# Reordered opening of an eight-expert attention stage, and five experts' key moves issued by another queue

## What was changed

The picks (nine short groups of DVE instructions for the overflow tiles) move from behind attend steps 0 to 8 of the start to behind one attend step in each of four rounds; the bias moves from tile 1's last maxima to tile 2's fourth; `select` moves two or three steps up and `norm` two steps down in the round; the pair of banks of expert 2's key projection is held longer in the planning; the high key parts of expert 2 move in the list, and the save of expert 1 with them; tile 0's maxima are moved by ACT's queue; the high key parts of experts 3 to 7 are moved by ACT's queue instead of SP's. `ATTEND_LAG` has the value that stood in the code.

```diff
+ATTEND_LAG = 2
...
+             2: [("select", n + 3)],
-             3: [("output", n - 2), ("output_taken", n - 2), ("norm", n - 1, 0), ("move_k_low", n + 2), ("gather_v", n + 1),
+             3: [("output", n - 2), ("output_taken", n - 2), ("move_k_low", n + 2), ("gather_v", n + 1),
...
-             5: [("select", n + 3), ("gather_k", n + 3, 0), ("split_w", n + 3), ...
+             5: [("norm", n - 1, 0), ("gather_k", n + 3, 0), ("split_w", n + 3), ...
...
-          ("project_taken", 2, 0), ("project_taken", 2, 1), ("select", 2)]
-HIGH_FROM_SYNC = [2]
+          ("project_taken", 2, 0), ("project_taken", 2, 1), ("move_k_high", 2), ("select", 2)]
+HIGH_FROM_SYNC, MAX_FROM_SCALAR = [2], [0]
+KEYS_FROM_SCALAR = range(3, E)
...
-    ("move_max", 0, 0): [("values_taken", 2), ("move_k_high", 2), ("split_k", 2, 0)],
-    ("move_max", 0, 1): [("split_k", 2, 1), ("save_k", 1), ("move_k_low", 2), ("load_kv", 4)],
+    ("move_max", 0, 0): [("save_k", 1), ("values_taken", 2), ("split_k", 2, 0)],
+    ("move_max", 0, 1): [("split_k", 2, 1), ("move_k_low", 2), ("load_kv", 4)],
...
-    ("maxima", 1, 7): [("bias", 0), ("bias_added", 0)],
+    ("maxima", 2, 3): [("bias", 0), ("bias_added", 0)],
...
-    ("norm", M - 1, 0): [("context", 0), ("norm", M - 1, 1)],
+    ("output_taken", M - 2): [("norm", M - 1, 0), ("context", 0), ("norm", M - 1, 1)],
...
-for i in range(PICK_STEPS):
-    BEHIND.setdefault(("attend", i // 7, i % 7), []).append(("picks", 0, i))
+for tile, steps in enumerate(((0, 1, 2), (3, 4, 5), (6, 7), (8,))):
+    BEHIND["attend", tile, STEPS - ATTEND_LAG] = [("picks", 0, i) for i in steps]
...
 HOLDS = {"maxima": 3, "attend": 3, "project": 5, "project_v": 5}
+LONG_HOLDS = {("project", 2, 0): 8}
...
-        until[pair], user[pair] = max(i, until[pair]) + HOLDS[step[0]], step
+        until[pair], user[pair] = max(i, until[pair]) + LONG_HOLDS.get(step, HOLDS[step[0]]), step
...
             def move_k_high(r, m):                              # SP
+                if m in KEYS_FROM_SCALAR:
+                    return
...
             def move_max(r, m, c):                              # SP
+                if m in MAX_FROM_SCALAR:
+                    return
...
+            def move_k_high(r, m):                              # ACT
+                if m in KEYS_FROM_SCALAR:
+                    r.wait(scores, step_count(m - QK_DEEP, STEPS - 1))
+                    r.wait(k_raw, two_count(m, 1))
+                    move_parts(act, ks[m % QK_DEEP], parts_k[m % 2], K_PARTS, False, k_moved[m % 2])
...
+            def move_max(r, m, c):                              # ACT
+                if m in MAX_FROM_SCALAR:
+                    r.wait(max_taken, two_count(m, c))
+                    act.dma_start(qs[m % QK_DEEP][SPLIT_ROWS:MAX_ROWS, c * HC:(c + 1) * HC, :], nm[c][:]).then_inc(max_moved[c], 16)
```

More of the change, by code:

```diff
@@ L800, in round_plan @@
                  ("save_y", n - 2), ("load_q", n + 4)],
-             5: [("select", n + 3), ("gather_k", n + 3, 0), ("split_w", n + 3), ("split_low", n + 3), ("save_v", n + 2), ("load_kv", n + 5)],
+             5: [("norm", n - 1, 0), ("gather_k", n + 3, 0), ("split_w", n + 3), ("split_low", n + 3), ("save_v", n + 2), ("load_kv", n + 5)],
              6: [("save_k", n + 2)],
@@ L806, in round_plan @@
         plan += [("maxima", n + 1, s)] + before.get(s, [])
-        tile, a = n + (s - 4) // STEPS, (s - 4) % STEPS
+        tile, a = n + (s - ATTEND_LAG - 2) // STEPS, (s - ATTEND_LAG - 2) % STEPS
         plan.append(("values", tile, a))
@@ L810, in round_plan @@
             plan += [("evacuate", tile, a // TK), ("move_out", tile, a // TK)]
-        plan += [("attend", n + (s - 2) // STEPS, (s - 2) % STEPS)] + after.get(s, [])
+        plan += [("attend", n + (s - ATTEND_LAG) // STEPS, (s - ATTEND_LAG) % STEPS)] + after.get(s, [])
     return plan
@@ L1532, in _ @@
             Rounds(act, {"attend": attend, "project_taken": project_taken, "values_taken": values_taken,
-                         "max_taken": max_copied, "evacuate": evacuate, "split_w": split_w, "q_taken": q_taken, "move_q_high": move_q_high, "gathered": gathered,
+                         "max_taken": max_copied, "move_max": move_max, "evacuate": evacuate, "split_w": split_w, "q_taken": q_taken, "move_q_high": move_q_high, "move_k_high": move_k_high, "gathered": gathered,
                          "output_taken": output_taken, "route_norm": route_norm, "route_turn": route_turn,
```

## The program it belongs to

```python
logits = h @ rW2.T + rb2;  probs = softmax(logits);  tp, ti = top_k(probs, 2)
tp = tp / tp.sum(-1, keepdims=True)
gates = moveaxis((one_hot(ti, 8) * tp[..., None]).sum(-2), -1, 0)
def expert_step(acc, (qw, qb, kw, kb, vw, vb, ow, ob, g)):
    q, k, v = heads(x @ qw.T + qb), heads(x @ kw.T + kb), heads(x @ vw.T + vb)   # 16 heads of 16
    p = softmax(einsum('bhqd,bhkd->bhqk', q, k) * scale)
    o = merge(einsum('bhqk,bhkd->bhqd', p, v)) @ ow.T + ob
    return acc + o * g[..., None]
```

## The kernel as it stood

| | before |
|---|---|
| median of 3 runs | 389.0 us |
| the profiled execution's own time / its span | 386.72 us / 384.9 us |
| spans of the 8 cores | 373.4 to 384.9 us |
| PE busy | 336.9 us (88%) |
| DVE busy | 250.3 us (65%) |
| ACT busy | 198.5 us (52%) |
| POOL busy | 159.5 us (41%) |
| DMA moved | 60.76 MB, mean 158 GB/s |

### One profiled run, no edit

How to read it: one execution, slowest core, us unless ns; L and a number is a source line. 1 busy time by engine, 2 the same in 40 slices (tenths; PEclk the granted TensorE clock), 3 DMA queues, 4 the chain that set the end, 5 groups by cost and what they waited for, 6 DMA issues and landing times. The chain is left out here.

```text
span 384.9 us, 9003 instructions; the slowest of 8 cores (373.4 to 384.9 us)
## 1 busy us (share of the span) xinstructions
PE 336.9 (88%) x3603; PEld 250.9 (65%) x3603; DVE 250.3 (65%) x463; ACT 198.5 (52%) x336; POOL 159.5 (41%) x175
## 2 busy tenths in 40 slices
PE   2879698967878799999999999889987799999996
PEld 1636577846546576677776676556544467898996
DVE  3369964894894865666667566768775655575224
ACT  1233735622545556675867765667553672545331
POOL 0047706342621737466492925253615331020334
PEclk9899999998987989999999999999999899999999
DMA  5880002588596975968769487969784250000000
GB/s 124 235 231 10 0 2 47 166 267 194 175 290 239 291 214 189 269 244 219 277 155 312 114 246 228 241 163 291 163 268 172 63 164 18 2 0 2 3 0 29
DMA packets 39045, 60.76 MB, mean 158 GB/s; under 512 B 5955, under 2 KB 23195, under 8 KB 36891
## 3 DMA queue, kind: packets, MB, share of 16 engines
q1 hardware_dynamic: 32907, 48.25, 42.8%
q0 software_dynamic: 1776, 9.96, 9.2%
q10 hardware_dynamic: 4320, 1.97, 2.0%
HBM read 24.10 MB, written 15.99 MB: 104 GB/s over the span
## 5 line engine op out<-in xcount | busy, mean ns | idle before, releaser
L1541 DVE TENSOR_REDUCE experts_nmx<-ps 128x2 f32<-128x1024 f32 x88 | 106.9, 1220 | 65.4 <-PE ps L1333 58.4
L1445 ACT ACTIVATE experts_prob<-ps 128x1024 f32<-128x1024 f32 x88 | 90.0, 1025 | 63.4 <-PE ps L1347 62.6
L1333 PE MATMUL ps<-experts_ks,experts_qs 96*128 96x512 bf16 x176 | 53.8, 389 | 12.9 <-issue 3.9
L1347 PE MATMUL ps<-experts_qs,experts_ks 99*128 99x128 bf16 x704 | 55.5, 222 | 6.6 <-DVE experts_nmx L1541 3.6
L1347 PEld LDWEIGHTS ps<-experts_qs,experts_ks 99*128 99x128 bf16 x704 | 40.4, 99 | 25.0 <-issue 18.4
L1365 PE MATMUL ps<-experts_prob,experts_values 128*32 128x128 f32 x1152 | 48.0, 284 | 0.9 <-ACT experts_prob L1445 0.5
L1365 PEld LDWEIGHTS ps<-experts_prob,experts_values 128*32 128x32 f32 x1152 | 28.1, 111 | 22.4 <-issue 16.7
L126 PE MATMUL ps<-main_const 128*128 128x128 f32 x298 | 40.0, 282 | 1.2 <-PEq L983 0.6
L126 PEld LDWEIGHTS ps<-main_const 128*128 128x128 f32 x298 | 37.3, 196 | 3.4 <-issue 2.4
L1812 POOL TENSOR_TENSOR experts_nd<-experts_nd 128x128 f32<-128x128 f32 x21 | 10.3, 490 | 59.2 <-DVE experts_nd L1573 59.2
L978 POOL TENSOR_TENSOR expert_weights_w_low<-expert_weights_w_raw,expert_weights_w_high 128x1024 fp32r<-128x1024 f32 x8 | 19.8, 2479 | 33.0 <-ACT expert_weights_w_high L972 33.0
(11 more groups left out here) (302 smaller groups left out, 632.2 us busy)
## 6 DMA issues: line engine op xcount, KB each, us to landing
experts_ks<-experts_parts_k SPq DMA_DIRECT2D x48, 256.0 KB
k_kept<-experts_parts_k SPq DMA_DIRECT2D x8, 768.0 KB, 5.8
v_kept<-experts_values SPq DMA_DIRECT2D x6, 1024.0 KB, 6.2
expert_weights_w_raw<-in_e_kv SPq DMA_DIRECT2D x8, 512.0 KB, 5.7
experts_nd<-experts_out_sb SPq DMA_DIRECT2D x44, 64.0 KB
experts_qs<-experts_parts_q SPq DMA_DIRECT2D x36, 64.0 KB
expert_weights_wq<-in_e_q SPq DMA_DIRECT2D x8, 256.0 KB, 5.0
expert_weights_wo<-in_e_o SPq DMA_DIRECT2D x8, 256.0 KB
```

The source lines that it names most:

```text
L1333: last = nc.tensor.matmul(pair_of("maxima", m, a)[:, j, :], qs[m % QK_DEEP][0:SPLIT_ROWS, 2 * a + j, :], ks[m % QK_DEEP][0:SPLIT_ROWS, 2 * ...
L1347: last = nc.tensor.matmul(pair_of("attend", m, a)[:, j, p * T:(p + 1) * T], ks[m % QK_DEEP][:, HC * c + h, k * P:(k + 1) * P], qs[m % QK_D ...
L1445: nc.scalar.activation(prob[:, k, :, :].rearrange("p (j h) n -> p j (h n)", j=2), pair_of("attend", m, a), ACT.Exp, scale=DH ** -0.5).then ...
L1541: nc.vector.tensor_reduce(nmx[:, 2 * a:2 * a + 2], pair_of("maxima", m, a), AX.X, ALU.max, negate=True)\
```

## A guess before measuring

PE was taken as nearly always busy from about 150 us, leaving gains only in the opening, 80 to 140 us, where it waits and runs at a lower clock: 1.5 + 3.5 + 3 = 8 us, from 389 to 381 us, range 374 to 388.

## On the chip

New time over old: 1.0148, so slower.

The changed kernel takes 394.69 us, the median of four runs (392.19 to 396.03), against 388.44 us (387.43 to 391.67) for the kernel before. The ratio is 1.0148, with a 95% interval of 1.0103 to 1.0193: slower by 1.5%. The profiled execution took 392.19 us, its span 390.3 us on core 1, the slowest core.

What follows compares the result with a forecast made beforehand.

Steps and rivals of the forecast that it cites:

- the term for the keys: Keys of experts 3 to 7 from ACT's queue: counted as nothing, as PE's waits listed none for keys there.
- the gain of 8 us forecast for the opening: Opening, 80 to 140 us: 1.5 + 3.5 + 3 = 8 us won, from 389 to 381 us.
- Three waits of PE in the opening shrink: Opening: 1.5 of 3.7 us won at expert 2's key banks; 3.5 of 5.0 us at DVE's maxima and the bias.
- The lower clock follows the waits: Three opening windows: lower granted clock costs at most 6.4 us; with half the waits gone, 3 us won.
- The strongest way to the other side: Busy DMA leaves opening's saves and moves unlanded; ACT's exponentials start about 1 us later a round: 394 us; slower by over 1%: 0.10.

## Review

### Why the prediction was wrong

The main cause of the slower time is the move of the keys' high parts of experts 3 to 7 to ScalarE's queue. Done alone in the kernel before it makes it slower by 1.7% (ratio 1.0168, 1.0114 to 1.0221); with everything else of the change left in and the keys back on SyncE the kernel is level with before (1.0012, 0.9965 to 1.0059). The second cause is why the rest then gains nothing: what the opening won was given back at one wait. The forecast of 381 us was 13.7 us too low: 5.8 us of it is the term for the keys, which was put at nothing (394.7 us with them on ScalarE, 388.9 without), and 7.9 us is the gain of 8 us forecast for the opening, of which the change by itself kept nothing.

- **The keys from ScalarE's queue were counted as nothing, because no wait for keys was on PE's list and ScalarE was busy for only half the span.** This is the step that failed first, and the one that made the kernel slower. The price of a move is not only when its bytes land but how long its issue holds the engine. On ScalarE a key move took 0.61 us to issue (median of 15 in the changed kernel), three of them 1.84 us in a quiet round and 5.12 us in the crowded opening of one run, with a DMA share of 1.02. They stand between two exponentials. PE then waits 0.9 us once in each of four rounds, and a round takes 22.9 us instead of 21.7. The busy share of ScalarE, half the span, leaves the issues out. The Trainium skill, "Perfetto Trace Analysis", section "DMA Instruction — HWDGE (DVE, Sync)", says that the issuing sequencer is held while the descriptors are generated and free only afterwards; the traces agree, with no exponential of ScalarE starting during the 1.84 us. The Trainium skill, "DMA: Bandwidth & Descriptors", section "Issuing engines are not separate DMA queues", calls the time of initiating a DMA usually small relative to the DMA itself. That is so here, 0.61 us against a median of 3.9 us from issue to landing. Yet three issues on an engine that PE waits for cost 1.2 us a round.
- **Three waits of PE in the opening shrink: that for the banks of expert 2's key projection by 1.5 us, those for DVE's maxima and for the bias by 3.5 us together.** The mechanism was right. PE's waits for DVE's maxima before attend steps (3.6 us) and for the bias (1.4 us) are gone; the wait for the key projection's banks is 1.9 us of 3.7, moved on to the value projection as forecast. A new wait of 1.4 us, of a maxima step for ScalarE's read of the value projection, takes a part back.
- **The lower clock follows the waits, and half of its cost comes back: 3 us.** This step failed as well. The clock followed a new wait. The opening reached tile 1's first attend step early, and that step had to wait 5 to 7 us for row maxima whose move SyncE issues only after three saves of values in series, and which then took 4 to 7 us more to be of use. PE then ran 10 us at a granted clock of 0.51. By the prediction's own sum the low clock costs (0.17 + 0.19 + 0.49) x 10 = 8.5 us in three windows of the changed kernel's slowest core, where it had counted 6.4 us before and 3 us of that as won. The prediction summed the waits that stood on PE's list of one core and did not ask which wait was hidden just behind them: before, the same move left SyncE at 121.5 us on that core and PE came 6.1 us later, just late enough not to wait; on two other cores PE already waited 1.1 and 0.9 us for it.
- **The sum of 8 us for the opening.** By itself the change won none of it: with only the keys put back on SyncE the time is that of before, and the stretch from the first maxima step to expert 3's value projection is 52.0 us (51.7 in the changed kernel, 50.3 before). With that and one thing that the change does not have, the move of tile 1's row maxima issued by ScalarE as soon as its data are ready, the stretch is 44.0 us. So 6.3 us could be won there; about 4.2 us reach the end (ratio 0.9891, 0.9837 to 0.9944), and part of the rest is lost in the next round, which takes 22.9 to 28.4 us on the eight cores for 21.7. In the opening the two delays lie at the same place: with only the row maxima mended (ratio 1.0070) the stretch is still 49.5 us, as PE waits 5.5 us there for an exponential that query and key moves on ScalarE hold up.
- **The strongest way to the other side: moves not landed in the earlier opening, and exponentials 1 us late a round, 394 us.** Both happened, and the time was 394.7. It was given a chance of 0.10. What would have raised it was in the trace of before: ScalarE already spent 1.85 us a round on issuing three query moves between two exponentials, so that three more had a price that could be read.

What was not tried: which of picks, bias, `select`, `norm` and the longer hold brings how much of the 6.3 us; the earlier move of tile 1's row maxima alone in the kernel before, where PE waits for it on two cores only, about 1 us; and an order in SyncE's list that puts the row maxima ahead of the saves.

### What to carry to other kernels

Before a transfer is given to a compute engine's queue, look up what that engine's issues cost in the trace (its queue rows, not its busy share) and which instruction stands next behind them: if the bottleneck waits for that one, the issue is on the path, however idle the engine looks. When a stretch is sped up, follow the next thing that it needs back through its queue, since a queue that takes its transfers in list order, with waits of its own, does not come earlier by itself. Look for it on all cores: a wait of 1 us on two of eight was the warning here. And where a change has two parts, price them apart; here one cost 1.7%, and the other won nothing until a third edit let it win 1.1%.

### What the runs showed of the hardware

The time to issue one and the same move on ScalarE's queue was not constant: three key moves took 1.84 us in a stretch with a DMA share of 0.71, and in the openings of three kernels 2.89 us (DMA share 0.86), 2.48 us (0.99) and 5.12 us (1.02). The shares are means over windows of 10 or 20 us. They do not order the last three, and what sets them was not tried; but I had expected a crowded DMA to delay the landing, not the issuing engine.

The landing was slow too, and not for its size. The 6 KB of row maxima took 4 to 7 us from the issue to PE's start when SyncE moved them behind a save of 1 MB; moves of 64 KB on ScalarE's queue landed in a median of 2.3 us in the same kernel. Moved by ScalarE 10 us earlier, they were not waited for at all.
